# Four of eight attention tiles turned by VectorE and DRAM instead of TensorE, with the d products and the low parts placed later

## What was changed

In layer 0 tiles 0 to 3 of each image are no longer transposed by TensorE. VectorE transposes each of them in blocks of 32x32 from `prob` into an SBUF buffer (three slots), one DMA stores it to DRAM (512 KB), and four DMAs load it back so that the blocks lie in the right partitions, as the full values, in `pt_lo`. ScalarE then copies the tile of 128x1024 to `pt_hi`, and the low part is subtracted in place: by GpSimd for tiles 0, 1 and 2, by VectorE for tile 3. Tiles 4 to 7 go the old way. The products d0 to d3 move from behind scores 1, 2, 4, 5 to behind scores 3, 4, 5, 6. av0 runs its 16 high and d_lo passes first, and its 8 passes with low parts last. av0 and av1 read their keys from the turned layout in runs of 32 elements. In the fourth image the load of `y_in` is issued before the turned tiles' DMAs. Left out below: declarations of semaphores, and hunks that only renumber the transposed tiles.

```diff
--- before.py
+++ after.py
@@ -52,7 +52,22 @@
 FIRST_A = ["a0", "a1", "a2", "a3"]
-D_STEPS = [1, 2, 4, 5]
+D_STEPS = [3, 4, 5, 6]
+TURNED = 4
+TR_IMAGE = T0_IMAGE - TURNED
+TR_SHIFT = IMAGES * TURNED
+QUAD = 32
+QUADS = P // QUAD
+TURN_SLOTS = 3
+TURN_DMA = QUADS * 16
+TURN_HIGH = {4: [0], 5: [1, 2], 6: [3]}
+TURN_LOW = {6: [3]}
+TURN_LOW_POOL = {4: [0], 5: [1, 2]}
+POOL_LOWS = 3
 TAIL0 = ["av0", "t6", ("av1", 0, 2), "t7", ("av1", 1, 2), "av2", "next_a0", ("av3", 0, 3), "next_a1",
@@ -216,6 +231,7 @@
 def build(nc, x, weights, vecs, out):
+    turn_dram = nc.dram_tensor("turn_scratch", (TURNED, P, N), F32, kind="Internal").ap()
     y_dram = nc.dram_tensor("y_scratch", (IMAGES, KT, P, N), F32, kind="Internal").ap()
     ctx = ExitStack()
     with ctx:
@@ -271,7 +287,7 @@
         x_lo = sb("x_lo", [P, KT, N], F32R, layer0)
         wk_hi = sb("wbc_hi", [P, KT, C], F32R, layer0)
         wk_lo = sb("wbc_lo", [P, KT, C], F32R, layer0)
-        sb("unused", [P, 3 * N], F32, layer0)
+        turned = sb("turned", [P, TURN_SLOTS, N], F32, layer0)
         d_hi = sb("d_hi", [P, NT, C], F32R, layer0)
         d_lo = sb("d_lo", [P, NT, C], F32R, layer0)
         y_out = sb("y_out", [P, 4, H], F32, layer0)
...
@@ -366,6 +388,18 @@
         def flat(ap):
             return ap.rearrange("p a b -> p (a b)")
+        def turned_tile(buf, t):
+            return buf[:, 0, :, :].rearrange("p j n -> p (j n)")[:, t * N:(t + 1) * N]
+        def turned_keys(buf, j):
+            return buf[:, 0, :, :].rearrange("p j n -> p (j n)").rearrange("p (m j c) -> p m j c", j=NT, c=QUAD)[:, :, j, :]
+        def turns_stored(i, t):
+            return FREE_CREDIT + 16 * (2 * i + t // TURN_SLOTS if t % TURN_SLOTS == 0 else i)
         def pt_block(buf, half_slot, t, h):
             return buf[:, half_slot, 4 * h:4 * h + 4, (t % 4) * P:(t % 4 + 1) * P]
...
@@ -420,14 +454,34 @@
                 sp.dma_start(y_in[:, :, :, :], y_dram[i].rearrange("k p (a n) -> p k a n", a=2)).then_inc(y_loaded, 16)
+            def store_turned(i, t):
+                sp.wait_ge(turn_ready, TURNED * i + t + 1)
+                sp.dma_start(turn_dram[t], turned[:, t % TURN_SLOTS, :]).then_inc(turn_stored[t % TURN_SLOTS], 16)
+            def load_turned(i, t):
+                sp.wait_ge(turn_stored[t % TURN_SLOTS], turns_stored(i, t) + 16)
+                blocks = turn_dram[t].rearrange("(q c) (g n) -> g c q n", q=QUADS, g=QUADS)
+                for g in range(QUADS):
+                    rows = turned_tile(pt_lo, t).bitcast(F32)[g * QUAD:(g + 1) * QUAD, :]
+                    sp.dma_start(rows.rearrange("c (q n) -> c q n", q=QUADS), blocks[g]).then_inc(turn_moved[t], 16)
             def image0(i, last):
                 plan = plan0(i, last)
+                if last:
+                    sp.wait_ge(y_stored, FREE_CREDIT + i * 64)
+                    load_y(0)
+                for t in range(TURNED):
+                    store_turned(i, t)
+                    if t > 0:
+                        load_turned(i, t - 1)
+                load_turned(i, TURNED - 1)
                 sp.wait_ge(y_stored, FREE_CREDIT + i * 64)
                 for a in range(4):
                     sp.dma_start(y_out[:, a, :], x[i, a % 2, :, (a // 2) * H:(a // 2 + 1) * H]).then_inc(res_loaded, 16)
-                if last:
-                    load_y(0)
-                else:
+                if not last:
                     sp.wait_ge(x_split, X_HALVES * (i + 1))
                     load_x(i + 1)
                 for name in plan.names:
@@ -515,6 +569,12 @@
                 nc.gpsimd.tensor_scalar(p, p, rsum[:, t % 2:t % 2 + 1], 1.0, ALU.mult, ALU.mult)\
                     .then_inc(prob_ready, 1)
+            def turn_low_of(i, t):
+                pool.wait_ge(turn_high, TURNED * i + t + 1)
+                nc.gpsimd.tensor_tensor(turned_tile(pt_lo, t), turned_tile(pt_lo, t).bitcast(F32),
+                                        turned_tile(pt_hi, t).bitcast(F32), ALU.subtract).then_inc(turn_low_pool, 1)
             def norm_chunk(n, c):
                 k, half = c // 2, c % 2
@@ -553,12 +613,16 @@
             with pool.Fori(0, IMAGES - 1) as i:
                 for t in range(T0_IMAGE):
                     normalise(T0_IMAGE * i, t)
+                    for turned_t in TURN_LOW_POOL.get(t, []):
+                        turn_low_of(i, turned_t)
             for t in range(T0_IMAGE):
                 if t == 0:
                     norm_squares(0)
                 if t == 2:
                     norm_root(0)
                 normalise(T0_IMAGE * (IMAGES - 1), t)
+                for turned_t in TURN_LOW_POOL.get(t, []):
+                    turn_low_of(IMAGES - 1, turned_t)
                 if t in NORM_STEPS0:
                     norm_chunk(0, NORM_STEPS0.index(t))
             normalise(T1_BASE, 0)
@@ -602,17 +666,35 @@
             def exp(t0, t):
                 act.wait_ge(max_ready, t0 + t + 1)
-                act.wait_ge(transposed, TRANS_CREDIT + 2 * (t0 + t) - 2)
+                act.wait_ge(transposed, TRANS_CREDIT + 2 * (t0 - TR_SHIFT + t) - 2)
+                exponential(t)
+            def exp0(i, t):
+                act.wait_ge(max_ready, T0_IMAGE * i + t + 1)
+                if 2 <= t < 2 + TURNED:
+                    act.wait_ge(turn_ready, TURNED * i + t - 1)
+                else:
+                    tiles = TR_IMAGE * i + (t - TURNED if t >= 2 + TURNED else t)
+                    act.wait_ge(transposed, TRANS_CREDIT - 2 + 2 * tiles)
+                exponential(t)
+            def turn_high_of(i, t):
+                act.wait_ge(turn_moved[t], TURN_DMA * (i + 1))
+                nc.scalar.activation(turned_tile(pt_hi, t), turned_tile(pt_lo, t).bitcast(F32), ACT.Copy)\
+                    .then_inc(turn_high, 1)
+            def exponential(t):
                 nc.scalar.activation(prob[:, t % 2, :], scores[:, t % 2, :], ACT.Exp,
                                      bias=negmax[:, t % 2:t % 2 + 1], scale=1.0,
                                      accum_out=rowsum[:, t % 2:t % 2 + 1]).then_inc(exp_ready, 1)
-            def trans_high(t0, t, av_before):
+            def trans_high(tr, t, av_before):
                 if t % 4 == 0 and av_before is not None:
                     wait_acc(av_before)
                 for h in range(2):
-                    act.wait_ge(transposed, TRANS_CREDIT + 2 * (t0 + t) + h + 1)
+                    act.wait_ge(transposed, TRANS_CREDIT + 2 * (tr + t) + h + 1)
                     nc.scalar.activation(pt_block(pt_hi, (t // 4) % 2, t, h),
                                          trans[:, h, :].rearrange("p (j n) -> p j n", n=P),
                                          ACT.Copy).then_inc(pt_high, 1)
@@ -674,17 +756,19 @@
                 def trans(t):
                     before = BASES["layer0"] + len(LAYER0) * (i - 1) + LAYER0.index("av3" if t >= 4 else "av1")
-                    trans_high(t0, t, before)
+                    trans_high(TR_IMAGE * i - TURNED, t, before)
                 for s in range(T0_IMAGE):
-                    if s >= LAG:
+                    if s >= LAG + TURNED:
                         trans(s - LAG)
-                    exp(t0, s)
+                    exp0(i, s)
                     if last and s - 1 in NORM_STEPS0:
                         norm_chunk_high(0, NORM_STEPS0.index(s - 1))
                     if s in D_STEPS:
                         n = D_STEPS.index(s)
                         high(d_part(d_hi, n), plan, f"d{n}")
+                    for t in TURN_HIGH.get(s, []):
+                        turn_high_of(i, t)
                 for name in ends(TAIL0_LAST if last else TAIL0):
                     n = int(name[-1])
                     if name == "s0":
...
@@ -814,9 +898,23 @@
                 nc.vector.tensor_scalar(p, p, rsum[:, t % 2:t % 2 + 1], 1.0, ALU.mult, ALU.mult)\
                     .then_inc(last_prob_ready, 1)
-            def trans_low(t0, t):
+            def turn(i, t):
+                dve.wait_ge(prob_ready, T0_IMAGE * i + t + 1)
+                dve.wait_ge(turn_stored[t % TURN_SLOTS], turns_stored(i, t))
+                nc.vector.transpose(turned[:, t % TURN_SLOTS, :],
+                                    prob[:, t % 2, :].rearrange("p (j g c) -> p g j c", g=QUADS, c=QUAD))\
+                    .then_inc(turn_ready, 1)
+            def turn_low_of(i, t):
+                dve.wait_ge(turn_high, TURNED * i + t + 1)
+                nc.vector.tensor_tensor(turned_tile(pt_lo, t), turned_tile(pt_lo, t).bitcast(F32),
+                                        turned_tile(pt_hi, t).bitcast(F32), ALU.subtract).then_inc(turn_low, 1)
+            def trans_low(tr, t):
                 for h in range(2):
-                    dve.wait_ge(pt_high, 2 * (t0 + t) + h + 1)
+                    dve.wait_ge(pt_high, 2 * (tr + t) + h + 1)
                     slot = (t // 4) % 2
                     nc.vector.tensor_tensor(pt_block(pt_lo, slot, t, h),
```

(68 more changed lines are left out.)

## What the kernel has to compute

```python
# layer 0, x: (4, 256, 1024)
Bm = einsum('oc,bcn->bon', Wb, x);  Cm = einsum('oc,bcn->bon', Wc, x);  Dm = einsum('oc,bcn->bon', Wd, x)
S = softmax(einsum('bcn,bcm->bnm', Bm, Cm), axis=-1)
x = gamma * einsum('bcm,bnm->bcn', Dm, S) + x
# layer 1
hn = group_norm(x, 32 groups) * gamma1 + beta1
q, k, v = conv1x1(hn, wq, bq), conv1x1(hn, wk, bk), conv1x1(hn, wv, bv)      # 4 heads of 64
attn = softmax(einsum('bhdq,bhdk->bhqk', q, k) * 64 ** -0.5, axis=-1)
out = x + conv1x1(einsum('bhqk,bhdk->bhdq', attn, v), wp, bp)
```

## The kernel as it stood

| | before |
|---|---|
| device time, median of 3 | 707.32 us (707.03 to 708.26) |
| the profiled execution: its time, its span | 707.59 us, 704.8 us |
| TensorE busy | 697.2 us, 99% |
| VectorE, ScalarE, GpSimd busy | 536.7 us (76%), 455.2 us (65%), 230.1 us (33%) |
| granted TensorE clock over the span | 1.00 |
| chain that ended last | PE 91%, DVE 4%, ACT 3% |
| stretch 140 to 202 us (third image, layer 0): `pt_hi` from a transposed half tile, ScalarE | 596 ns |
| the same stretch: `pt_lo` of a half tile, VectorE | 681 ns |
| the same stretch: `d_hi` (ScalarE), `d_lo` (VectorE), each of 128x512 | 604 ns, 680 ns |
| the same stretch: reciprocal of the row sum | 158 ns |
| store of 256 KB to DRAM, issue to landing | 2.0 us |
| load of 512 KB of `x`, issue to landing in the same stretch | 7.4 us |

### Profiler output for the unedited kernel

One profiled execution on the slowest core, in us unless ns is written; L12 is line 12 of the kernel. 1 busy time (PEld: TensorE's weight loads), 2 busy tenths in 40 slices (PEclk: granted clock), 3 DMA queues, 4 the chain that ended last, 5 costly groups with the idle time before them and its releaser, 6 DMA issues.

```text
span 704.8 us, 11733 instructions
## 1 busy us (share of the span) xinstructions
PE 697.2 (99%) x3924; PEld 595.0 (84%) x3924; DVE 536.7 (76%) x878; ACT 455.2 (65%) x822; POOL 230.1 (33%) x216
## 2 busy tenths in 40 slices
PE   8999999999999999999999999999999999999997
PEld 7888888888888888888888888888988888888886
DVE  4665365456547738899888899888889988889996
ACT  5452254145226516889777779777778877778874
POOL 0220121022013303466332446424356533334431
PEclk9999999999999999999999999999999999999999
DMA  8001300040030175500357300165401155501001
GB/s 279 5 2 45 116 19 15 30 134 0 34 119 27 45 181 125 159 1 1 76 135 175 94 32 31 48 162 127 142 15 45 45 116 124 134 16 46 1 31 60
DMA packets 29128, 52.69 MB, mean 75 GB/s; under 512 B 3488, under 2 KB 5792, under 8 KB 29088
## 3 DMA queue, kind: packets, MB, share of 16 engines
q1 hardware_dynamic: 29088, 52.19, 26.8%
HBM read 18.62 MB, written 8.39 MB: 38 GB/s over the span
## 4 chain that ended last, share of the span: by engine, by line
PE 91%; DVE 4%; ACT 3%; issue 1%; DMA 1%; SPq 0%; DVEq 0%; ACTq 0%
PE acc L1134 45%; PE scores L1134 27%; PE trans L1168 18%; DVE negmax L803 2%; ACT prob L606 1%; DVE pt_lo L821 1%; ACT pt_hi L616 1%; DMA x_raw<-in_x 1%; DVE o_sum L1038 0%; DVE rsum L808 0%; DVE x_lo L899 0%; ACT x_hi L627 0%; ACT o_sum L724 0%; SPq L389 0%; DVE y_res L1047 0%
## 5 line engine op out<-in xcount | busy, mean ns | idle before, releaser
L515 POOL TENSOR_SCALAR prob<-prob,rsum 128x1024 f32<-128x1024 f32 x159 | 179.7, 1131 | 426.8 <-DVE rsum L808 426.8
L616 ACT ACTIVATE pt_hi<-trans 128x512 fp32r<-128x512 f32 x320 | 174.6, 595 | 128.9 <-PE trans L1168 128.1
L803 DVE TENSOR_REDUCE negmax<-scores 128x1 f32<-128x1024 f32 x160 | 194.3, 1215 | 45.0 <-PE scores L1134 44.1
L821 DVE TENSOR_TENSOR pt_lo<-trans,pt_hi 128x512 fp32r<-128x512 f32 x320 | 204.6, 681 | 7.0 <-ACT pt_hi L616 6.5
L606 ACT ACTIVATE prob<-scores,negmax 128x1024 f32<-128x1024 f32 x160 | 179.3, 1120 | 30.2 <-DVE negmax L803 28.7
L1168 PEld LDWEIGHTS trans<-ident,prob 128*128 128x128 f32 x1280 | 147.5, 140 | 26.9 <-issue 3.9
L1168 PE MATMUL trans<-ident,prob 128*128 128x128 f32 x1280 | 167.7, 273 | 1.3 <-DVE pt_lo L821 1.1
L1134 PE MATMUL scores<-k_st,q_st 128*128 128x512 f32 x512 | 137.8, 391 | 0.0
L1134 PEld LDWEIGHTS scores<-k_st,q_st 128*128 128x128 f32 x512 | 95.8, 188 | 20.5
L1134 PE MATMUL acc<-pt_hi,v_st 128*128 128x512 f32 (+1 forms) x264 | 106.8, 407 | 0.6 <-DVE pt_lo L821 0.6
L1134 PE MATMUL acc<-pt_lo,v_st 128*128 128x512 f32 (+1 forms) x264 | 101.0, 385 | 0.0
(11 more groups left out here) (127 smaller groups left out, 891.9 us busy)
## 6 DMA issues: line engine op xcount, KB each, us to landing
k_st<-qk SPq DMA_DIRECT2D x64, 256.0 KB, 4.8
q_st<-qk SPq DMA_DIRECT2D x64, 128.0 KB, 2.4
x_raw<-in_x SPq DMA_DIRECT2D x8, 512.0 KB, 7.2
y_out<-in_x SPq DMA_DIRECT2D x16, 256.0 KB, 3.7
y_scratch<-y_out SPq DMA_DIRECT2D x16, 256.0 KB, 2.0
y_in<-y_scratch SPq DMA_DIRECT2D x4, 1024.0 KB, 7.7
y_res<-y_scratch SPq DMA_DIRECT2D x16, 256.0 KB, 3.6
out<-y_res SPq DMA_DIRECT2D x14, 256.0 KB, 2.1
```

The costliest lines, as they stand in the source:

```text
L515: nc.gpsimd.tensor_scalar(p, p, rsum[:, t % 2:t % 2 + 1], 1.0, ALU.mult, ALU.mult)\
L616: nc.scalar.activation(pt_block(pt_hi, (t // 4) % 2, t, h), trans[:, h, :].rearrange("p (j n) -> p j n", n=P), ACT.Copy).then_inc(pt_high, 1)
L803: nc.vector.tensor_reduce(negmax[:, t % 2:t % 2 + 1], scores[:, t % 2, :], AX_X, ALU.max, negate=True).then_inc(max_ready, 1)
L821: nc.vector.tensor_tensor(pt_block(pt_lo, slot, t, h), trans[:, h, :].rearrange("p (j n) -> p j n", n=P), pt_block(pt_hi, slot, t, h).bitc ...
```

## Expected

The prediction took TensorE to bound layer 0 and summed -13.9 + 1.5 + 8.4 + 9.8 = +5.8, some 713 us. As engines may drain a little sooner, it put the likeliest at 712 us, range 705 to 719.

## Measured

Slower: a run takes 1.2% more time than it did.

| | before | after |
|---|---|---|
| device time, median | 707.36 us (707.03 to 708.26, 4 runs) | 716.25 us (714.64 to 718.24, 4 runs) |
| ratio after / before | | 1.0125, 95% interval 1.0104 to 1.0146 |
| profiled execution: time, span | 707.59, 704.8 us | 714.64, 712.9 us |
| TensorE busy | 697.2 us | 689.9 us |
| granted TensorE clock over the span | 1.00 | 0.993 (0.988 to 0.990 in the other three runs) |

The changed kernel is 1.25% slower. First the page of the changed kernel, the lines on what the change touched. In this kernel `acc<-pt_hi,d_hi` are the AV products, L912 is VectorE's subtraction of turned tile 3, L575 GpSimd's subtraction of the others, L684 ScalarE's copy of a turned tile.

What follows compares the result with a forecast made beforehand.

Steps and rivals of the forecast that it cites:

- 128 transposes saved: TensorE in layer 0: 16 tiles' transposes at 0.87 us each leave it, 13.9 us saved.
- scores of tiles 0 to 3 without work between: Layer 0: reciprocal, maximum and exponential no longer fit under 2.74 us of scores; 0.4 us an image, 1.5 in all.
- idle time, three images: End of scores: TensorE waits for `d_lo` of d3 behind ScalarE's copy and VectorE's work; about 2.8 us, 8.4 for three.
- idle time, fourth image: GpSimd subtracts two turned tiles (2 x 2.6 us) before its norm chunk, ScalarE waits for it; idle about 9.8 us.
- unavoidable: After scores 7: maximum and `d_lo`, less 0.87 us of transposes, cost 1.1 us in each of three images.
- The round trip: Turned tiles through DRAM by DMA: 8 to 9 us, estimated from 2.0 and 7.4 us, landing just before ScalarE's need.

## Afterwards

### Why the prediction was right in its total, and where its terms missed

The prediction said 712 us, range 705 to 719; measured were 716.25 against 707.36. The direction and the mechanism held; that the total came as near as it did is in part luck, as the table shows: waits forecast 3.4 us too long stood against 5.9 us of costs that the sum did not have.

**Main cause.** TensorE was the bound of layer 0, and the change took 16 tiles' transposes off it (13.9 us). But it also put d3 behind the seventh scores, where its move out of PSUM stands on VectorE behind the subtraction of turned tile 3 and the maximum of tile 7, while TensorE may not begin the AV products without it. TensorE then idled 2.31, 2.41 and 2.33 us in the first three images and 0.94 + 7.41 us in the fourth: 15.4 us, more than was saved. Two separate edits show it: with only VectorE's subtraction of turned tile 3 moved to the end of the next step the kernel took 707.58 us (ratio 1.0017), and with only the d products back at their old steps 707.32 us (1.0011), against 1.0125. Neither edit cured the fourth image, in which the norm work of layer 1 comes on top: from its scores to layer 1's first transposes it took 83.32 us in the changed kernel, 79.93 and 82.11 us with the two edits, and 75.23 us before.

| term | forecast, us | measured, us |
|---|---|---|
| 128 transposes saved | -13.9 | -13.9 |
| scores of tiles 0 to 3 without work between | +1.5 | 48 matmuls in 11.49, 11.11 and 11.12 us in the first three images, not 4 x 2.74 = 10.96; about +0.9 |
| idle time, three images | +8.4 | 2.31 + 2.41 + 2.33 = +7.05 |
| idle time, fourth image | +9.8 | +8.35 |
| AV products on the turned layout | none | 48 matmuls x 0.010 x 4 = +1.9 |
| start of the first AV product after a wait | none | 5.74 us for 24 matmuls with keys in one run, 5.46 before; 4 x 0.27 = +1.1 |
| low clock | none | +2.9 |
| sum | +5.8 (712 to 713 us) | +8.3 |

The change cost 8.9 us, so 0.6 us have no term. The clock's term is the least certain, 1.9 us either way by the intervals; the idle times are those of one execution.

- *The end of the scores, forecast at 2.8 us of idle time in an ordinary image (one of the first three), as `d_lo` of d3 stands behind VectorE's subtraction and the maximum of tile 7:* right in its links and near in size (2.3 to 2.4). The forecast called 1.1 us of it unavoidable, the maximum of tile 7 and `d_lo` of d3 alone; 1.2 us were left when the subtraction was moved out of the way.
- *The fourth image, whose 9.8 us of idle time were put down to GpSimd's two subtractions ahead of its norm chunk, for which ScalarE waits:* the size was near (8.35), and the chain of the changed kernel runs through these links; how much of the idle time they account for is shown only in part. With the norm chunk ahead of the subtractions the kernel took 712.23 us and TensorE still idled 5.51 us. About 2.1 us of it were new: VectorE's subtraction of turned tile 3, both inputs in SBUF, took 3.30 us instead of 1.22 while GpSimd made its own. The Trainium skill, SBUF — State Buffer, section Who interferes with whom, says that a VectorE instruction with two SBUF inputs contends with a GpSimd instruction that reads SBUF; the 3.30 us agree with it.
- *The clock:* the step that failed is that idle time was priced at its own length. The granted clock fell to 0.50 in the 7.41 us of idle time, and the first 12 matmuls of av0 took 5.48 us, against 3.11 when matmuls whose result nobody reads filled the idle time of all images. With those the clock was 1.00 in every run, and the loss shrank from 1.25 to 0.84%. The Trainium skill, TensorE: Matmul & The Clock Gate, section What's actually happening, says that the low clock is the default and activity releases it; the trace agrees (0.50 from 236 us on, in the idle time, and 1.00 from 246 us on, behind the first 12 of av0's matmuls).
- *The turned layout:* the sum had no term for it. Keys in runs of 32 elements cost 2.4 us by the times: with the idle time filled, 712.55 us, against 710.12 in a kernel that also read the keys in one run of 512 elements, in the wrong order.
- *The start after a wait:* the sum had no term for this either. An AV product that TensorE waits for loses about 0.27 us more than the wait, as its first matmul no longer overlaps the transposes ahead of it (24 matmuls in 5.74 us, against 5.46 without the wait).
- *The loop of maximum, exponential and reciprocal, forecast to stretch scores 1 to 3 by 0.4 us an image:* it stretched them, by 0.5 us in the first image but only 0.15 in the second and third.
- *The round trip, forecast at 8 to 9 us and to land just before ScalarE wants the tile:* in the second image turned tile 2 had landed 10.4 us after VectorE was done with it (92.25 to 102.68 us), and ScalarE waited 0.67 us for it. Such waits came to 1.8 us over the four images; what they add to TensorE's idle time was not tested.

### What to carry to other kernels

When work is taken off the bounding engine, follow the last thing that its next stage waits for through every in-order list on the way: here one subtraction standing a step too early on VectorE, with nothing added or removed, was worth 7.6 us of 8.9. Look at the last image or stage by itself: two edits that mended the ordinary images left the fourth 4.7 and 6.9 us longer than in the kernel before. Price an idle gap of TensorE at its length plus what the fallen clock adds to the work behind it. When two kernels differ by such gaps, look at the mean granted clock of every run before a difference of 2 or 3 us is explained by anything else.

### What the runs showed of the hardware that was not expected

- The clock also fell behind gaps of 2.3 us: in one execution it did so in two of three such gaps, and av0's 24 matmuls took 7.49 and 7.45 us instead of 5.97; in another execution it fell in none of the three. Runs of the changed kernel spread over 3.6 us, those with the gaps filled over 1.4.
- A moving operand of 512 fp32r elements in 16 runs of 32 made each matmul of the AV product come 0.010 us later (12 in 2.84 instead of 2.74 us).
- VectorE transposed 128x1024 float32 values in blocks of 32x32 in 1.25 us, about its row maximum's 1.22.
- Beside two GpSimd subtractions the same VectorE subtraction took 3.30 us in one kernel and 2.74 us in another, for 1.22 alone. In both it ended 1.1 us after GpSimd's second one, about its own length, however early it had begun.
